# Two transformer layers on one core: the down weights dequantised by VectorE inside the FFN, and the q and k norms summed behind the projection

### What is the reference?

```python
x = x + attn0(layernorm(x)) + lora_ffn0(layernorm(x))
xn = layernorm(x)
# second layer
def dequant_nf4(q, absmax, shape):            # q: int32 codes 0..15
    w = NF4_CODE[q.reshape(-1)].reshape(-1, 64) * absmax[:, None]
    return w.reshape(shape)
Wg, Wu = dequant_nf4(gate_q, ...), dequant_nf4(up_q, ...)   # (1792, 512)
Wd = dequant_nf4(down_q, ...)                                # (512, 1792)
h = silu(xn @ Wg.T) * (xn @ Wu.T)
x = x + attn1(xn) + h @ Wd.T
```

### What does the change do?

The 21 dequantisation steps move from the group attention into the FFN: behind each of the 28 products of the first two token blocks VectorE runs 11 of them (14 x 21 = 294 in all), straight into the down weights' tile in SBUF. The DRAM copy goes away; codes and scales are loaded in the FFN. Gate and up are now computed for two token blocks, then down for both. In the projection of layer 1 the squares of all tiles are kept, and 64 small matmuls and one copy behind the loop make the norms. The polynomial of a step is the same; `upper` becomes bf16.

```diff
+DOWN_RATE = 11
...
-            for k in range(2):
-                b["sq", k] = sb(c, f"sq{k}", [P, RB, P], BF16)
+            b["sq"] = sb(c, "sq", [P, NT, RB, P], BF16)
...
 # project_tensor, in the loop over tiles
-                if l == 1:
-                    pe.wait_ge(sem("squared_1"), CREDIT + i + 1)
-                    pe.wait_ge(sem("norms_kept_1"), CREDIT + i)
-                    for c in range(RB - 1):
-                        mm = nc.tensor.matmul(NORM_PS[:, c * 8:c * 8 + 8], b["sq", k][:, c, :], by_head[:, :], start=True, stop=True)
-                    mm.then_inc(sem("norms_done_1"), 1)
 # behind it
+            if l == 1:
+                pe.wait_ge(sem("squared_1"), NT)
+                for i in range(NT):
+                    for c in range(RB - 1):
+                        mm = nc.tensor.matmul(NORM_PS[:, i // NB, c * 8:c * 8 + 8, i % NB], b["sq"][:, i, c, :], by_head[:, :],
+                                              start=True, stop=True)
+                mm.then_inc(sem("norms_done_1"), 1)
...
 # project_scalar, in the loop; one copy of all norms stands behind it now
-                    act.wait_ge(sem("norms_done_1"), CREDIT + i + 1)
-                    nc.scalar.activation(norms[:, seq, :, bass.ds(pos, 1)].rearrange("p h a -> p (h a)"), NORM_PS,
-                                         ACT.Copy).then_inc(sem("norms_kept_1"), 1)
...
 # group_vector
                         for n in CHUNKS_AT[s]:
                             largest(n, u + 1)
-                            if down and n < DOWN_STEPS:
-                                down_step(n, u, k % 2)
...
 # ffn_sync
-            eng.dma_start(b["wd"][:, :, :], wd_d.rearrange("c p n -> p c n")).then_inc(sem("wd_in"), 16)
+            for c in range(MC):
+                if c >= 2:
+                    eng.wait_ge(sem("down_made"), c - 1)
+                eng.dma_start(b["q", c % 2][:, :], down_q[c * P:(c + 1) * P, :]).then_inc(sem(f"down_in{c % 2}"), 16)
+                if c >= 1:
+                    eng.wait_ge(sem("down_made"), c)
+                for h in range(2):
+                    eng.dma_start(b["am"][64 * h:64 * h + 64, :],
+                                  down_am[2 * c + h:2 * c + h + 1, :].to_broadcast([64, D])).then_inc(sem("down_am_in"), 16)
...
 # ffn_tensor: for each t, gate/up of both blocks k, then down of both
-                    pe.wait_ge(sem("wd_in"), 16)
+                for k in range(2):
+                    tb = t * 2 + k
                     pe.wait_ge(sem("h_ready_f"), CREDIT + (tb + 1) * MC)
                     for a in range(TW // P):
                         pe.wait_ge(sem("down_added_f"), CREDIT + tb * (TW // P) + (a - 3))
                         for m in range(MC):
+                            if a == 0:
+                                pe.wait_ge(sem("down_made"), m + 1)
...
 # ffn_vector
+            for t in range(TB // 2):
                 for k in range(2):
                     tb = t * 2 + k
                     for m in range(MC):
+                        v.wait_ge(sem("sil_ready_f"), CREDIT + tb * MC + (m + 1))
+                        v.wait_ge(sem("down_done_f"), CREDIT + (tb - 1) * (TW // P))
+                        dve.tensor_tensor(b["h"][:, k, m, :], banks[:, 2 + m % 2, :], b["sil", m % 2][:, :],
+                                          ALU.mult).then_inc(sem("h_ready_f"), 1)
+                        if t == 0:
+                            for at in range((k * MC + m) * DOWN_RATE, (k * MC + m + 1) * DOWN_RATE):
+                                if at < MC * DOWN_STEPS:
+                                    down_step(at // DOWN_STEPS, at % DOWN_STEPS)
+                for i in range(t * 2 * (TW // P), (t + 1) * 2 * (TW // P)):
+                    a = i % (TW // P)
                     v.wait_ge(sem("down_done_f"), CREDIT + i + 1)
```

More of the change, by code:

```diff
@@ L101, in kernel_program @@
     w_d = nc.dram_tensor("gate_up_weights", [2, KC, P, M], F32, kind="Internal").ap()
-    wd_d = nc.dram_tensor("down_weights", [MC, P, D], F32, kind="Internal").ap()
     ctx = ExitStack()
@@ L203, in kernel_program @@
         ZT_PS = banks[0:NE * NR, 7, 0:P]
-        NORM_PS = banks[:, 6, 0:H]
+        NORM_PS = banks[:, 6, :].rearrange("p (s h j) -> p s h j", s=2, h=H)
         N_WEIGHTS = [9, 3]
@@ L257, in transpose_x @@
                 mm.then_inc(sem(f"x_transposed_{l}"), 1)
-            credit(pe, l, "x_transposed", "qkv_done", "gl_done", "r_transposed", "z_transposed", "up_done", "norms_done")
+            credit(pe, l, "x_transposed", "qkv_done", "gl_done", "r_transposed", "z_transposed", "up_done")
             pe.wait_ge(sem(f"weights_in_{l}"), 16 * N_WEIGHTS[l])
@@ L310, in copy_x @@
                 nc.scalar.activation(b["xT", k][:, :, :], TX_PS, ACT.Copy).then_inc(sem(f"xT_ready_{l}"), 1)
-            credit(act, l, "sd_ready", "xT_ready", "part1_ready", "zT_ready", "squared", "norms_kept")
+            credit(act, l, "sd_ready", "xT_ready", "part1_ready", "zT_ready")
             act.wait_ge(sem(f"consts_ready_{l}"), 1)
@@ L329, in body @@
                     act.wait_ge(sem("part1_ready_1"), CREDIT + i + 1)
-                    act.wait_ge(sem("norms_done_1"), CREDIT + i - 1)
-                    nc.scalar.activation(b["sq", k][:, 0:RB - 1], b["parts", k][:, 0, 0:RB - 1], ACT.Square)
-                    nc.scalar.activation(b["sq", k][:, RB - 1], b["parts", k][:, 0, RB - 1], ACT.Square,
+                    sq = b["sq"][:, bass.ds(i, 1)].rearrange("p a c n -> p (a c) n")
+                    nc.scalar.activation(sq[:, 0:RB - 1], b["parts", k][:, 0, 0:RB - 1], ACT.Square)
+                    nc.scalar.activation(sq[:, RB - 1], b["parts", k][:, 0, RB - 1], ACT.Square,
                                          accum_out=key_norms[:, seq, bass.ds(pos, 1)]).then_inc(sem("squared_1"), 1)
-                    act.wait_ge(sem("norms_done_1"), CREDIT + i + 1)
-                    nc.scalar.activation(norms[:, seq, :, bass.ds(pos, 1)].rearrange("p h a -> p (h a)"), NORM_PS,
-                                         ACT.Copy).then_inc(sem("norms_kept_1"), 1)
                 if l == 0:
@@ L340, in project_scalar @@
             over_tiles(act, body)
+            if l == 1:
+                act.wait_ge(sem("norms_done_1"), 1)
+                nc.scalar.activation(norms[:, :, :, :], NORM_PS, ACT.Copy)
         def project_vector(v, l, b):
@@ L1166, in group_buffers @@
             b["ones"] = sb(c, "gones", [P, P], BF16)
[L1167 to L1173, removed]
             return b
@@ L1219, in spread_max @@
                                   b["turned", half][3 * h:3 * h + 3, :]).then_inc(sem(f"nm_in{half}{k}_0"), 16)
[L1221 to L1233, removed]
             def store(u):
@@ L1238, in store @@
                 eng.dma_start(o_d[0][u].rearrange("(c p) d -> p c d", p=P), b["O", k][:, :, :]).then_inc(sem(f"o_out{k}_0"), 16)
-            credit_dma(eng, "o_out0_0", "o_out1_0", "down_out0", "down_out1")
+            credit_dma(eng, "o_out0_0", "o_out1_0")
             eng.wait_ge(sem("att_consts_0"), 1)
@@ L1248, in group_sync @@
                 load(u)
-            for c in range(2):
-                load_down(c)
             for u in range(UNITS):
[L1252 to L1255, removed]
                 if u + 1 < UNITS:
@@ L1265, in group_sync @@
                 eng.wait_ge(sem(f"o_out{k}_0"), ONE_DMA + 16 * UNITS // 2)
-                eng.wait_ge(sem(f"down_out{k}"), ONE_DMA + 16 * MC // 2)
         def group_tensor(pe, b):
@@ L1466, in normalise @@
                                   ALU.mult).then_inc(sem("o_normal_0"), 1)
[L1468 to L1498, removed]
             def unit(u, k, left):
-                down = not isinstance(u, int) or u < MC
                 for s in range(1, NSTEP + 1):
@@ L1629, in ffn_buffers @@
             b["wd"] = sb(c, "w_down", [P, MC, D])
-            b["h"] = sb(c, "h", [P, MC, TW])
+            b["h"] = sb(c, "h", [P, 2, MC, TW])
+            for k in range(2):
+                b["q", k] = sb(c, f"down_q{k}", [P, D], I32)
+            b["am"] = sb(c, "down_am", [P, D])
+            b["mag"] = sb(c, "down_mag", [P, D])
+            b["above"] = sb(c, "down_above", [P, D])
+            b["upper"] = sb(c, "down_upper", [P, D], BF16)
             for k in range(2):
@@ L1670, in ffn_tensor @@
                         for m in range(MC):
-                            mm = nc.tensor.matmul(banks[:, 4 + a, :], b["h"][:, m, a * P:(a + 1) * P], b["wd"][:, m, :],
+                            if a == 0:
+                                pe.wait_ge(sem("down_made"), m + 1)
+                            mm = nc.tensor.matmul(banks[:, 4 + a, :], b["h"][:, k, m, a * P:(a + 1) * P], b["wd"][:, m, :],
                                                   start=(m == 0), stop=(m == MC - 1))
@@ L1685, in ffn_vector, with down_step @@
             credit(v, "f", "h_ready", "down_added")
[L1686 to L1693, removed]
+            def down_step(c, n):
```

(39 more changed lines are left out.)

### What does the profiler show before the change?

The page is one execution under the profiler, slowest core; times in us unless marked ns, Lnnn a source line. Parts: engine busy times, 40 slices in busy tenths (PEclk is TensorE's granted clock), DMA queues, the critical chain, the costliest instruction groups (busy, mean ns, idle before and its releaser), DMA issues.

```text
span 4596.7 us, 76959 instructions
## 1 busy us (share of the span) xinstructions
PE 3623.5 (79%) x20241; PEld 1516.8 (33%) x20241; DVE 2912.7 (63%) x7144; ACT 2123.3 (46%) x4657; POOL 1939.9 (42%) x4116
## 2 busy tenths in 40 slices
PE   6867878888886637777777777777777777899998
PEld 3432222232233312333333333333333333344443
DVE  4656777777733448888888888888788885000001
ACT  0102333333331157777777777777777774000000
POOL 7777887778840034344344434434433431000000
PEclk8876787888797756767767767767767766999999
DMA  2233233232112210000000000000000000300003
GB/s 79 68 74 59 49 61 62 56 62 52 36 47 54 64 44 16 12 19 19 11 20 18 12 20 18 12 19 19 12 19 19 11 12 4 116 9 9 0 0 82
DMA packets 299877, 158.09 MB, mean 34 GB/s; under 512 B 235312, under 2 KB 256816, under 8 KB 299344
## 3 DMA queue, kind: packets, MB, share of 16 engines
q1 hardware_dynamic: 292176, 130.25, 12.9%
q0 software_dynamic: 7168, 22.03, 1.5%
HBM read 105.79 MB, written 45.61 MB: 33 GB/s over the span
## 4 chain that ended last, share of the span: by engine, by line
issue 23%; PE 21%; POOLq 11%; DVE 6%; POOL 5%; DVEq 2%; DMA 1%; ACT 1%; SPq 0%; ACTq 0%
PE banks L1663 8%; POOLq L854 5%; PE banks L1671 4%; PE banks L268 2%; PE banks L1599 2%; DVE top L968 2%; POOL pmove L837 1%; DVEq L955 1%; POOLq L838 1%; DVE y L1057 1%; POOL pgap L847 1%; POOLq L844 1%; POOL pflag L834 1%; POOLq L856 1%; POOLq L846 1%
## 5 line engine op out<-in xcount | busy, mean ns | idle before, releaser
L777 ACT ACTIVATE junk<-S,probe 128x256 bf16<-128x256 f32 (+6 forms) x1568 | 1277.1, 820 | 78.8 <-POOLq L895 58.1
L653 PE MATMUL banks<-K,Q 128*128 128x512 bf16 (+3 forms) x1472 | 585.2, 439 | 384.8 <-DVE S L921 212.9
L786 ACT ACTIVATE PT<-banks 128x512 f32<-128x512 f32 (+1 forms) x640 | 348.4, 545 | 402.5 <-PE banks L704 384.9
L1392 ACT ACTIVATE gPT<-banks 128x1024 f32<-128x1024 f32 x320 | 299.7, 937 | 499.9 <-PE banks L1310 352.9
L900 POOL TENSOR_TENSOR probe<-excess,cnt 128x7 f32<-128x7 f32 x192 | 40.0, 209 | 962.3 <-ACT junk L777 961.4
L960 DVE TENSOR_SCALAR_CACHE_REDUCE y<-S,probe 128x256 bf16<-128x256 f32 (+6 forms) x448 | 393.6, 878 | 47.3 <-issue 0.2
L1278 PE MATMUL banks<-gK,gQ 128*128 128x512 bf16 (+3 forms) x768 | 280.7, 394 | 179.3 <-DVE gmax L1435 130.8
L921 DVE TENSOR_SCALAR_CACHE_REDUCE S<-banks 128x640 f32<-128x640 f32 (+7 forms) x512 | 381.3, 751 | 55.7 <-PE banks L656 53.2
L1663 PE MATMUL banks<-ffn_x,w_gu 128*128 128x512 f32 x896 | 387.5, 595 | 12.1 <-DMA w_gu<-gate_up_weights 12.1
L968 DVE MAX8 top<-banks 128x8 f32<-128x256 f32 (+6 forms) x448 | 371.4, 829 | 29.7 <-issue 19.5
L720 PE MATMUL banks<-PT,V 128*32 128x128 f32 x4608 | 336.2, 339 | 57.4 <-ACT PT L786 35.1
(11 more groups left out here) (222 smaller groups left out, 6431.2 us busy)
## 6 DMA issues: line engine op xcount, KB each, us to landing
gQ<-qkT SPq DMA_DIRECT2D x128, 128.0 KB, 4.2
Q<-qkT SPq DMA_DIRECT2D x256, 64.0 KB, 2.1
qkT<-parts SPq DMA_DIRECT2D x96, 160.0 KB, 2.4
o<-attended SPq DMA_DIRECT2D x32, 256.0 KB, 3.0
K<-qkT SPq DMA_DIRECT2D x256, 32.0 KB, 2.0
gate_up_weights<-dq_res POOLq DMA_DIRECT2D x32, 224.0 KB, 2.3
w_gu<-gate_up_weights SPq DMA_DIRECT2D x14, 512.0 KB, 8.2
xin<-in_x SPq DMA_DIRECT2D x16, 256.0 KB, 2.8
```

Of the source, the lines that this page charges most:

```text
L653: mm = nc.tensor.matmul(ps[:, lo:hi], b["Q", k][:, r, j * P:(j + 1) * P], b["K", k][:, lo:hi], start=True, stop=not (diagonal or lacking i ...
L777: nc.scalar.activation(b["junk", (m + k) % 2][:, 0:width(j)], b["S", k % 2][:, r, x:x + width(j)], ACT.Sign, bias=b["probe", k % 2][:, r, ...
L786: nc.scalar.activation(b["PT", slot(s)][:, :, 0:wide], score_T(s)[:, :, 0:wide], ACT.Exp).then_inc(sem("p_ready_1"), 1)
L1392: nc.scalar.activation(b["PT", slot(s)][:, :, 0:wide], score_banks(s).rearrange("p a (h q) -> p (a h) q", h=2)[:, :, 0:wide], ACT.Exp).the ...
```

### How long did it take before?

| what | us |
|---|---|
| median of three runs (lowest to highest) | 4607.17 (4603.09 to 4609.07) |
| the profiled execution, its own time | 4598.39 |
| its span in the trace | 4596.7 |
| busy in the span: TensorE, VectorE, ScalarE, GpSimd | 3623.5, 2912.7, 2123.3, 1939.9 |
| mean granted TensorE clock | 0.775 of full speed |
| last store of the group attention starts | 1333.04 |
| GpSimd's last gate/up store of the dequantisation starts | 1332.70 |
| first FFN matmul starts | 3924.82 |

### What did the forecast say?

VectorE's 21 steps were taken to bound the first layer's attention loop, and TensorE once they are gone. Attention, FFN and second projection summed as 4607 - 210 + 42 - 13 = 4426 us; predicted 4425 us, range 4365 to 4490 us.

### Faster or slower?

Change in run time: -5.5%.

The changed kernel took 4350.81 us (median of 4 runs, 4344.80 to 4360.47) against 4605.13 us (median of 4 runs, 4596.73 to 4609.07): a ratio of 0.9452, 95% interval 0.9427 to 0.9477.

What follows compares the result with a forecast made beforehand.

Steps and rivals of the forecast that it cites:

- TensorE sets the pace once the steps are gone: First layer's attention: VectorE's 21 steps held the loop at 62.1 us a unit; without them TensorE would set the pace.
- The one unit of the old loop without a chunk took 44.6 us, but it loads no K and Q, so 47 us for the loop: First layer's attention: unit 14's 44.6 us, raised for K and Q loads, gave about 47 us a unit after the change.
- The saving is 14 units at 15 us: First layer's attention: 14 units each save 15 us, 210 us in all.
- The steps run at 0.69 and 0.43 us in the FFN, so a slot is 8.6 us and the FFN loses 42 us: FFN, GpSimd idle: slots of 8.6 us against TensorE's 6.87 us lose 48 us, less about 6 us of bubbles: +42 us.
- The projection gains 28 us and gives 15 us back to GpSimd's presence: Second projection: 33 us without the norms' stand, less 5 us behind the loop and perhaps 15 us beside GpSimd: -13 us.
- The pair attention, which needs GpSimd, should not wait for its dequantisation: Pair stage: would start near 1420 us, after GpSimd's dequantisation ends near 1330 us, so no wait.
- It ends slower if the attention saves nothing and the FFN steps keep 1101 ns: Attention saves almost nothing; FFN slots of 13 us lose 171 us, total near 4765 us; chance of slower 0.04.

### Why was the prediction wrong in size and right in direction?

The main cause of the measured outcome is that VectorE's dequantisation steps held the loop of the group attention, and they are gone from it: that stage fell by 264.7 us where the span fell by 253.5 us, and the other stages nearly cancel. With 19 of the 21 steps left out of the old kernel, and all transfers kept, a unit (one of the 16 rounds of that loop) took 45.3 us in place of 62.1 us; in the changed kernel it takes 44.4 us.

- *TensorE sets the pace once the steps are gone.* Right. The old loop put one step between a maximum and the next, and TensorE could not write the next scores until a bank's maximum was taken. The old kernel's timeline of VectorE shows it, a step of 1.56 us and a maximum of 0.68 us in turn; below it, from the view of waits over units 1 to 13 (us in total, times, longest), what TensorE's matmuls waited for a maximum in the old kernel and then in the changed one:

```profile
393.44 1.56 DVE L1487 SCALAR_TENSOR_TENSOR w_above<-w_above,w_mag 128x512 f32<-128x512 f32 x1
394.93 0.68 DVE L1435 TENSOR_REDUCE gmax<-banks 128x1 f32<-128x512 f32 x1
395.70 1.56 DVE L1487 SCALAR_TENSOR_TENSOR w_above<-w_above,w_mag 128x512 f32<-128x512 f32 x1
397.19 0.68 DVE L1435 TENSOR_REDUCE gmax<-banks 128x1 f32<-128x512 f32 x1
```

```profile
PE banks L1278 <- DVE gmax L1435: 97.0, 105, 3.3
```

```profile
PE banks L1250 <- DVE gmax L1407: 22.1, 25, 2.1
```

- *The one unit of the old loop without a chunk took 44.6 us, but it loads no K and Q, so 47 us for the loop.* This is the step that failed first. The loads cost nothing that shows: the loop runs at 44.4 us with them. Fourteen units at 2.6 us too many are 36 us. The cautious figure had no row behind it; the measured unit should have stood. It held the rise of the clock as well (granted 0.96 of full speed, where the loop had 0.79), which the sum never named. That 44.6 and 44.4 us agree so closely is luck: the same unit took 42.2 to 47.4 us in the other kernels traced, and 46.1 us in the changed one.
- *The saving is 14 units at 15 us.* It left out the start. In the old kernel VectorE's second block of maxima stood behind the first step, which waited for the first chunk's scales, queued behind the stage's first loads of K and Q. That wait is in the old timeline, with its releaser in brackets:

```profile
382.94 0.43 DVE L1477 TENSOR_SCALAR w_mag<-wq 128x512 f32<-128x512 int32 x1 [17.65 <-DMA wam<-in_down_am]
```

  With only the first and last step of each chunk left in the old kernel the wait was still there; in the changed kernel it is gone. It explains about 17 us of the 55 us by which the stage beat its forecast of 210 us.
- *The steps run at 0.69 and 0.43 us in the FFN, so a slot is 8.6 us and the FFN loses 42 us.* The prices were right (693 and 427 ns), the slot a little high: from the fourth Silu at 3674.09 us to the last of the two blocks at 3872.27 us, 24 slots took 8.26 us each. What was not foreseen is a wait of 9.0 us for the first codes, which stand behind the gate and up weights in SyncE's queue. From the first Silu at 3645.91 us to the last, 27 slots took 226.4 us, where 6.87 us each would make 185.5 us: 40.9 us lost; the 6.0 us of waits ahead of the down matmuls are gone, and the stage lost 34.5 us. The timeline of the changed kernel's VectorE there:

```profile
3646.55 0.69 DVE L1680 TENSOR_TENSOR h<-banks,sil 128x512 f32<-128x512 f32 x1 [22.27 <-ACT sil L1635]
...
3656.19 0.43 DVE L1651 TENSOR_SCALAR down_mag<-down_q 128x512 f32<-128x512 int32 x1 [8.95 <-DMA down_q<-in_down_q]
```

- *The projection gains 28 us and gives 15 us back to GpSimd's presence.* Both terms were too small. With the norms moved alone the stage fell from 238.4 to 191.4 us, 47 us: TensorE stood 30 us less, and its busy time fell by 17 us as its clock rose (0.74 to 0.82). In the changed kernel, beside GpSimd, 20.5 us of that were lost. The net was 26.5 us and not 13 us.
- *The pair attention, which needs GpSimd, should not wait for its dequantisation.* Right: GpSimd's last store of gate and up starts at 1314.12 us and the stage at 1352.35 us, 38 us later.
- *It ends slower if the attention saves nothing and the FFN steps keep 1101 ns.* Neither came: the attention saved 264.7 us, and a multiply-add step cost 693 ns in the FFN.

The price of the old arrangement divides further. With GpSimd's own dequantisation held back until the attention was over, all 21 steps in place, a unit took 52.4 us: 9.7 of the 17.7 us were the price of two engines dequantising at once, and the multiply-add step cost 692 ns where its median was 1101 ns. With the steps spread over the whole unit it took 57.2 us, so spreading them was worth 4.9 us.

The 6.7 us by which the pair attention grew are not explained: its code is unchanged, and it took 2266.5 to 2268.1 us in four of the six kernels traced, 2274.3 us in the changed kernel and 2287.8 us in the one with two steps a chunk.

### What carries over to other kernels?

Work put into an engine's idle time is free only where no other engine waits for that engine's next instruction: VectorE was busy 78% of this loop, and 21 steps of 13 to 21 us a unit still cost the unit 17.7 us. Look for an instance of the loop that runs without the work (a last iteration, a tail) and read its time; here it gave 44.6 us for a loop that then ran at 44.4 us, though one such unit is a rough measure (42.2 to 47.4 us over the kernels traced). And price a step beside the engines that will be active in its new place: the same step cost 1.1 us beside GpSimd and 0.69 us without it.

### What did the hardware show that was not expected?

In TensorE's own time the slower clock took more than the waits that went with it (the granted clock is 1.00 at 2.4 GHz and 0.50 at 1.2 GHz, so values between are mixtures). In the old loop TensorE stood 10.1 us of a 62.1 us unit, in many short waits, and was granted 0.79 of full speed on average; standing 3.4 us of 44.4 us, it was granted 0.98. The busy time of the same matmuls fell by 11.0 us, the standing by 6.7 us. This divides TensorE's time; it does not show the clock's part of the saving. Where VectorE's steps set the pace, a faster TensorE may only have waited longer, and no run separates the two. The kernels between lie in order: 0.88 at 57.2 us, 0.93 at 52.4 us. Yet in the FFN's slots of 8.26 us, of which TensorE is busy for about 7 us, the windows show 1.00 throughout but for the one with the 9 us wait (0.83).

GpSimd's dequantisation slows VectorE in some operations and not in others. In the second projection of the changed kernel, beside GpSimd for most of it, a difference of a PSUM and an SBUF operand kept its 0.82 us, while a sum of two SBUF operands, 0.48 us alone, had a median of 1.13 us among the 16 tiles. In the old group attention a step with a single SBUF operand was slowed too: the one that makes `w_upper` took 428 ns with GpSimd held back and had a median of 1288 ns beside it. The Trainium skill's page "SBUF — State Buffer", section "Who interferes with whom", says that a VectorE instruction with two SBUF inputs contends with a GpSimd instruction that reads SBUF, and one with a single SBUF input outside the 2-port modes does not. The traces here agree for two inputs: 692 ns without GpSimd and a median of 1101 ns with it for the multiply-add. The slowed step with a single input would have to fall under the exception, a 2-port mode; no run here shows in which mode it ran.
